# A selective state space layer with adaptive norms and experts: scans over one state of both batches, and another place for a convolution and the z projections

## What was changed

A unit of drive now holds one state of both batches, contiguous; VectorE makes two scans of 1024 tokens in a step. The decay of each batch's first token is set to zero once, so that the scan starts anew in the second batch, and ScalarE writes the decays of the other 511 tokens of each batch. TensorE makes each unit by 32 matmuls of 32 columns where it made 16 of 64. The second half's convolution moves from behind the sums of step 5 to behind the drives of step 8, and all z projections behind the sums of step 6 (half of them stood behind the drives of step 8). The product for du is one instruction over 1024 tokens, in token order.

```diff
@@ geometry @@
-BANK_T = SEQ // 2
-BLK_B = BANK_T // BLK
-NBLK = CH_B * BLK_B
+NBLK = SEQ // BLK
+BLK_B = NBLK // 2
@@ order of the parts of a turn @@
-           + [(7 + h / 2, f"conv{h}{b}") for h in range(HALVES) for b in range(CH_B)]
-           + [(8 + h / 2, f"z{h}{b}") for h in range(HALVES) for b in range(CH_B)]
+           + [(7 + h, f"conv{h}{b}") for h in range(HALVES) for b in range(CH_B)]
+           + [(8.5, f"z{h}{b}") for h in range(HALVES) for b in range(CH_B)]
@@ GpSimd, once at the start @@
+            pool.memset(decay[:, :, :, :].rearrange("p n s (b t) -> p (n s b) t", b=CH_B)[:, :, 0:1], 0.0
+                        ).then_inc(s_const, 1)
@@ ScalarE, exps @@
+            def later_tokens(a):
+                return a.rearrange("p (b t) -> p b t", b=CH_B)[:, :, 1:SEQ]
...
                 for s in range(2):
-                    last = act.activation(decay[:, DECAY_SLOT[k], s, :], dt[:, half, :], ACT.Exp,
-                                          scale=a_neg[:, half, 2 * pair + s:2 * pair + s + 1])
+                    last = act.activation(later_tokens(decay[:, DECAY_SLOT[k], s, :]), later_tokens(dt[:, half, :]),
+                                          ACT.Exp, scale=a_neg[:, half, 2 * pair + s:2 * pair + s + 1])
@@ VectorE, product @@
-                product_of(j, half, 0)
-                product_of(j, half, 1).then_inc(s_du, 1)
+                dve.tensor_tensor(du[:, :], dt[:, half, :], u[:, parity(j), half, :], ALU.mult).then_inc(s_du, 1)
@@ VectorE, scans @@
-                for b in range(CH_B):
-                    dve.wait_ge(s_drive, 2 * step + b + 1)
-                    if b and known(step, 1):
-                        dve.wait_ge(s_decay, 1)
-                    pairs = drive[:, b, :].rearrange("p (t s) -> p t s", s=2)
-                    t0 = slice(b * SEQ, (b + 1) * SEQ)
-                    for s in range(2):
-                        last = dve.tensor_tensor_scan(h[:, k % H_RING, s, t0], decay[:, DECAY_SLOT[k], s, t0],
-                                                      pairs[:, :, s], 0.0, ALU.mult, ALU.add)
-                    last.then_inc(s_scan, 1)
+                for s in range(2):
+                    dve.wait_ge(s_drive, 2 * step + s + 1)
+                    dve.tensor_tensor_scan(h[:, k % H_RING, s, :], decay[:, DECAY_SLOT[k], s, :], drive[:, s, :], 0.0,
+                                           ALU.mult, ALU.add).then_inc(s_scan, 1)
@@ TensorE, prepare_part @@
-                if k in (7, 7.5):
-                    half = int(2 * (k - 7))
+                if k in (7, 8):
+                    half = int(k - 7)
...
-                if k in (8, 8.5):
-                    half = int(2 * (k - 8))
-                    for b in range(CH_B):
-                        dst = claim(banks, f"z{half}{b}", i, j, i - 1)
...
+                if k == 8.5:
+                    for half in range(HALVES):
+                        for b in range(CH_B):
+                            dst = claim(banks, f"z{half}{b}", i, j, i - 1)
...
@@ TensorE, transpose_du @@
-                    pe.wait_ge(s_low_b0 if b == 0 and known(2 * j + half, 1) else s_low, 2 * j + half + 1)
+                    if b == 0 and known(2 * j + half, 1):
+                        pe.wait_ge(s_low_b0, 1)
+                    pe.wait_ge(s_low, 2 * j + half + 1)
@@ TensorE, drives @@
-                for b in range(CH_B):
-                    if known(i * STEPS + k, 1):
-                        pe.wait_ge(s_duT, b + 1)
-                    unit = 2 * (i * STEPS + k) + b
+                if known(i * STEPS + k, 1):
+                    pe.wait_ge(s_duT, 2)
+                for s in range(2):
+                    unit = 2 * (i * STEPS + k) + s
                     if not known(unit, 2):
                         pe.wait_ge(s_scan, unit - 1)
 
-                    for n in range(BLK_B):
-                        for q in range(2):
-                            rows, at = slice(q * ROWS, (q + 1) * ROWS), 2 * (q * BANK_T + n * BLK)
-                            last = pe.matmul(drive[:, b, at:at + 2 * BLK], duT[rows, half, b * BLK_B + n, :],
-                                             diag[rows, pair, b * BLK_B + n, :], start=True, stop=True)
+                    for n in range(NBLK):
+                        for b in range(CH_B):
+                            rows, at = slice(b * ROWS, (b + 1) * ROWS), b * SEQ + n * BLK
+                            states = diag[rows, pair, n, :].rearrange("p (t s) -> p t s", s=2)
+                            last = pe.matmul(drive[:, s, at:at + BLK], duT[rows, half, n, :], states[:, :, s],
+                                             start=True, stop=True)
                     last.then_inc(s_drive, 1)
```

More of the change, by code:

```diff
@@ L270, in adaln_block @@
         s_cond, s_vecb = sem("s_cond"), sem("s_vecb")
-        s_xn_b1, s_soft_b0, s_log_b0, s_log1p_b0, s_dt_b0, s_du_b0, s_high_b0, s_low_b0, s_decay_b0 = (
+        s_xn_b1, s_soft_b0, s_log_b0, s_log1p_b0, s_dt_b0, s_du_b0, s_high_b0, s_low_b0 = (
             sem(n) for n in ("s_xn_b1", "s_soft_b0", "s_log_b0", "s_log1p_b0", "s_dt_b0", "s_du_b0", "s_high_b0",
-                             "s_low_b0", "s_decay_b0"))
+                             "s_low_b0"))
         s_csilu, s_mod, s_modsb, s_rows = sem("s_csilu"), sem("s_mod"), sem("s_modsb"), sem("s_rows")
@@ L388, in adaln_block @@
         block = ctx.enter_context(nc.Block())
-        N_WEIGHTS, N_CONST, LINKS = 7, 23, 12
+        N_WEIGHTS, N_CONST, LINKS = 7, 24, 12
         @block.sync
@@ L667, in exps @@
                     act.wait_ge(s_aneg, 1)
-                    for b, (dt_done, done) in enumerate(((s_dt_b0, s_decay_b0), (s_dt, s_decay))):
-                        t0 = slice(b * SEQ, (b + 1) * SEQ)
+                    for b, dt_done in enumerate((s_dt_b0, s_dt)):
+                        t1 = slice(b * SEQ + 1, (b + 1) * SEQ)
                         act.wait_ge(dt_done, 1)
                         for s in range(2):
-                            last = act.activation(decay[:, 0, s, t0], dt[:, 0, t0], ACT.Exp, scale=a_neg[:, 0, s:s + 1])
-                        last.then_inc(done, 1)
+                            last = act.activation(decay[:, 0, s, t1], dt[:, 0, t1], ACT.Exp, scale=a_neg[:, 0, s:s + 1])
+                    last.then_inc(s_decay, 1)
                     return
@@ L732, in high_part @@
                         act.wait_ge(du_done, 1)
-                        act.copy(du_parts[:, b * BLK_B:(b + 1) * BLK_B, :, 0, :], du[:, b * SEQ:(b + 1) * SEQ].rearrange(
-                            "p (k q t) -> p k q t", q=2, t=BLK)).then_inc(done, 1)
+                        act.copy(du_parts[:, :, b, 0, :], du[:, b * SEQ:(b + 1) * SEQ].rearrange("p (k t) -> p k t", t=BLK)
+                                 ).then_inc(done, 1)
                     return
                 act.wait_ge(s_du, n + 1)
-                act.copy(du_parts[:, :, :, 0, :], du[:, :].rearrange("p (k q t) -> p k q t", q=2, t=BLK)).then_inc(s_high, 1)
+                act.copy(du_parts[:, :, :, 0, :], du[:, :].rearrange("p (b k t) -> p k b t", b=CH_B, t=BLK)).then_inc(s_high, 1)
             def copy_duT(j, half, banks):
@@ L976, in product_of @@
                 t0 = slice(b * SEQ, (b + 1) * SEQ)
[L977 to L980, removed]
+                return dve.tensor_tensor(du[:, t0], dt[:, half, t0], u[:, parity(j), half, t0], ALU.mult)
             def softplus(j, half):
@@ L1017, in low_part @@
                     for b, (high, done) in enumerate(((s_high_b0, s_low_b0), (s_high, s_low))):
-                        blocks = slice(b * BLK_B, (b + 1) * BLK_B)
                         dve.wait_ge(high, 1)
-                        dve.tensor_tensor(du_parts[:, blocks, :, 1, :], du[:, b * SEQ:(b + 1) * SEQ].rearrange(
-                            "p (k q t) -> p k q t", q=2, t=BLK), du_parts[:, blocks, :, 0, :], ALU.subtract).then_inc(done, 1)
+                        dve.tensor_tensor(du_parts[:, :, b, 1, :], du[:, b * SEQ:(b + 1) * SEQ].rearrange(
+                            "p (k t) -> p k t", t=BLK), du_parts[:, :, b, 0, :], ALU.subtract).then_inc(done, 1)
                     return
                 dve.wait_ge(s_high, 2 * j + half + 1)
-                dve.tensor_tensor(du_parts[:, :, :, 1, :], du[:, :].rearrange("p (k q t) -> p k q t", q=2, t=BLK),
+                dve.tensor_tensor(du_parts[:, :, :, 1, :], du[:, :].rearrange("p (b k t) -> p k b t", b=CH_B, t=BLK),
                                   du_parts[:, :, :, 0, :], ALU.subtract).then_inc(s_low, 1)
@@ L1139, in scans @@
                 step = i * STEPS + k
-                dve.wait_ge(s_decay_b0 if known(step, 1) else s_decay, step + 1)
+                dve.wait_ge(s_decay, step + 1)
                 if not known(step, H_RING):
                     dve.wait_ge(s_sum, step - H_RING + 1)
-                for b in range(CH_B):
-                    dve.wait_ge(s_drive, 2 * step + b + 1)
-                    if b and known(step, 1):
```

(27 more changed lines are left out.)

## The computation

```python
# x: 16 batches x 512 tokens x 128; 256 inner channels, 16 states
x_in, z = split(layernorm_mod(x) @ in_proj_w.T)
x_conv = silu(causal_depthwise_conv(x_in) + conv_b)
dt_raw, B, C = split(x_conv @ x_proj_w.T)
delta = softplus(dt_raw @ dt_proj_w.T + dt_proj_b)
A = -exp(A_log)
for t in tokens:                                # one recurrence per channel and state
    h = exp(delta[t] * A) * h + (delta[t] * x_conv[t]) * B[t]
    y[t] = sum over states of h * C[t]
out = ((y + x_conv * D_skip) * silu(z)) @ out_proj_w.T
x = x + ga * out
x = x + gb * top1_expert_ffn(layernorm_mod2(x)) # 8 experts, squared relu
```

## Baseline

| what | before |
|---|---|
| median of 3 runs | 1031.34 us (1030.41 to 1032.14) |
| profiled execution, its own time | 1032.69 us |
| its span | 1030.9 us |
| VectorE (DVE) busy | 900.0 us, 87% |
| TensorE (PE) busy | 740.9 us, 72% |
| ScalarE (ACT) busy | 674.6 us, 65% |
| GpSimd (POOL) busy | 675.2 us, 65% |
| chain that ended last: DVE, PE, issue | 50%, 22%, 14% |
| one turn, 441 to 544 us: DVE, PE, POOL, ACT busy | 98.91, 72.88, 77.20, 76.49 us |
| its granted TensorE clock | 0.86 |

### One profiled run, no edit

The page is one execution under the profiler, slowest core; times in us unless marked ns, Lnnn a source line. Parts: engine busy times, 40 slices in busy tenths (PEclk is TensorE's granted clock), DMA queues, the critical chain, the costliest instruction groups (busy, mean ns, idle before and its releaser), DMA issues.

```text
span 1030.9 us, 25089 instructions
## 1 busy us (share of the span) xinstructions
PE 740.9 (72%) x9094; PEld 633.2 (61%) x9124; DVE 900.0 (87%) x1380; ACT 674.6 (65%) x948; POOL 675.2 (65%) x291
## 2 busy tenths in 40 slices
PE   5377658667868686767767775877675751899995
PEld 2265556566557556655656565766564731899995
DVE  3799999999999999999999999999999944477774
ACT  7867678966887587768776877687653230454542
POOL 1177677666976696679667966886587353265765
PEclk9578889986997798889788987888796765899998
DMA  2401220141224113401431142114101726444542
GB/s 68 166 22 43 83 63 22 36 152 42 68 77 162 36 40 103 141 29 56 121 106 37 49 145 82 45 41 164 62 24 40 212 98 203 123 140 130 142 133 67
DMA packets 77438, 92.11 MB, mean 89 GB/s; under 512 B 8016, under 2 KB 62624, under 8 KB 77344
## 3 DMA queue, kind: packets, MB, share of 16 engines
q1 hardware_dynamic: 70944, 73.38, 23.5%
q0 software_dynamic: 6400, 17.34, 4.6%
HBM read 65.74 MB, written 20.76 MB: 84 GB/s over the span
## 4 chain that ended last, share of the span: by engine, by line
DVE 50%; PE 22%; issue 14%; ACT 6%; DMA 3%; POOL 2%; DVEq 1%; SPq 1%; ACTq 0%; POOLq 0%
DVE h L1150 39%; PE drive L1515 6%; PE y L1528 6%; PE y L1454 4%; DVE late_w L965 3%; PE side L1312 2%; DVE e_dt L998 2%; ACT decay L678 2%; POOL sorted_d L558 1%; DMA h<-mod_rows_d 1%; PE drive L1435 1%; DVE du_parts L1024 1%; DVE dt L1003 1%; PE side L1503 1%; ACT u L772 1%
## 5 line engine op out<-in xcount | busy, mean ns | idle before, releaser
L606 POOL TENSOR_TENSOR h<-h,c_rep 128x2048 f32<-128x2048 f32 x125 | 510.6, 4085 | 245.0 <-DVE h L1150 75.2
L1150 DVE TENSOR_TENSOR_SCAN h<-decay,drive 128x512 f32<-128x512 f32 x512 | 580.7, 1200 | 23.1 <-PE drive L1435 20.8
L678 ACT ACTIVATE decay<-dt,a_neg 128x1024 f32<-128x1024 bf16 x254 | 276.8, 1144 | 66.6 <-DVE h L1150 66.4
L1454 PE MATMUL y<-ident_f,h 128*128 128x128 f32 x2048 | 306.9, 314 | 3.6 <-POOL h L606 2.6
L1454 PEld LDWEIGHTS y<-ident_f,h 128*128 128x128 f32 x2048 | 282.8, 166 | 13.1 <-issue 4.1
L1435 PE MATMUL drive<-late_w,duT 64*128 64x64 bf16 x4096 | 109.6, 201 | 158.7 <-DVE h L1150 154.2
L1435 PEld LDWEIGHTS drive<-late_w,duT 64*128 64x128 bf16 x4096 | 82.2, 101 | 201.0 <-DVE h L1150 161.5
L628 POOL DMA_INDIRECT out<-h2T,ids x72 | 86.4, 1200 | 67.0 <-DVE h2T L1250 50.5
L558 POOL DMA_INDIRECT sorted_d<-h,slot_i x64 | 68.2, 1066 | 36.4 <-DMA h<-mod_rows_d 13.7
L902 ACT ACTIVATE u<-drive 128x512 f32<-128x512 f32 x72 | 42.7, 593 | 64.4 <-PE drive L1515 63.6
L1515 PE MATMUL drive<-decay,c_rep 128*128 128x128 f32 x576 | 69.5, 280 | 0.7 <-ACT decay L893 0.7
(11 more groups left out here) (167 smaller groups left out, 875.8 us busy)
## 6 DMA issues: line engine op xcount, KB each, us to landing
c_rep<-c_rows_d SPq DMA_DIRECT2D x64, 512.0 KB, 7.8
decay<-sorted_d SPq DMA_DIRECT2D x72, 128.0 KB
decay<-sorted_d SPq DMA_DIRECT2D x72, 64.5 KB
x_sb<-x_in SPq DMA_DIRECT2D x9, 512.0 KB, 4.0
x<-x_in SPq DMA_DIRECT2D x8, 512.0 KB, 5.9
h<-x SPq DMA_DIRECT2D x8, 512.0 KB, 3.5
h<-mod_rows_d SPq DMA_DIRECT2D x16, 256.0 KB, 11.2
late_w<-w_fc_in SPq DMA_DIRECT2D x8, 256.0 KB, 5.5
```

The source lines that it names most:

```text
L606: pool.tensor_tensor(hk, hk, c_rep[:, pair, :, :], ALU.mult).then_inc(s_hc, 1)
L678: last = act.activation(decay[:, DECAY_SLOT[k], s, :], dt[:, half, :], ACT.Exp, scale=a_neg[:, half, 2 * pair + s:2 * pair + s + 1])
L1150: last = dve.tensor_tensor_scan(h[:, k % H_RING, s, t0], decay[:, DECAY_SLOT[k], s, t0], pairs[:, :, s], 0.0, ALU.mult, ALU.add)
L1454: last = pe.matmul(y[:, b, q * P:(q + 1) * P], h[:, k % H_RING, s, t0:t0 + P], ident_f[:, :], start=first and q == 0, stop=final and q == ...
```

## Forecast, written ahead of the run

The prediction took VectorE to bound the scan stage and summed 1031 - 20 (fewer scans) - 15 (convolution's wait) + 9 (charges) = 1005 us, between 993 and 1019, with chance 0.91 of being faster.

## Timing with the edit

The kernel now needs 0.92% more time.

The changed kernel takes 1040.54 us (1038.23 to 1043.76, 4 runs) against 1031.2 us before (1030.41 to 1032.14): ratio 1.0092, 95% interval 1.0064 to 1.0121. It is slower by 0.9%, and its runs spread over 5.5 us where those of before spread over 1.7. The profiled execution took 1038.23 us, its span is 1036.5 us. The forecast was 1005 us.

A forecast was written before the change was run, and what follows sets the result against it.

The forecast's parts named there:

- VectorE bounds the scan stage: From about 40 to 822 us VectorE is busy some 99 of every 103 us, mostly with scans.
- Fewer, longer scans save about 20 us: VectorE's scans: 256 of 1024 elements replace 512 of 512, so fixed cost is paid less; up to 24.6 us, taken as 20.
- The convolution behind the drive of step 8 saves about 15 us: TensorE's order: the second convolution no longer delays step 8's scan, 2.14 us late; about 15 us over seven chunks.
- Doubled drive matmuls, the later z and the later start cost 9 us together: Charge of 9 us: twice the drive matmuls, less room before step 10's decay, first scan waiting about 1 us for both batches.
- The way it could end slower: a 32-column matmul that costs well over a 64-column one: TensorE, near full in low-clock stretches, would be late with most drives; near 1040 us; chance of slower 0.06.

## Looking back

### Why the prediction was wrong

The measured outcome, 0.9% slower (1040.5 us against 1031.2; ratio 1.0092, interval 1.0064 to 1.0121), has one main cause: the drives' doubled instructions make TensorE's program outrun its supply. The program comes in packets of 256 instructions over a DMA queue of its own, named "instruction". The page of before shows 75 of its packets, that of after 107. In after TensorE stops inside units of drives for 7.4, 5.9 and 3.2 us where it waits for no other engine, each time until 1.4 to 1.5 us after the end of the next instruction packet. Over 20 us that reach into one of these stops (490 to 510) the DMA queues move other loads and the spreading of C, the 512 KB transfers that copy rows of C to all partitions, but no instruction packet. With the spreading of C cut down to 32 elements a partition and the program left as long, the changed kernel took 1017.5 us; with the spreading whole and the drives made by half as many matmuls it took 1018.7 us. The kernel before gained nothing when its own spreading was cut down (ratio 0.9998), and lost 1.6% when nothing but its drive matmuls were split in two. So the loss is (1.0092 - 0.9866) x 1031 = 23 us, and it needs both: the longer program and the transfers that its blocks wait behind. Which DMA ring or engine holds a block back was not measured.

The Trainium skill, page "Runtime: NRT & Kernel Launch", section "Instruction fetch mechanics", says that an engine's program is refilled in blocks of 16 KiB, 256 instructions, over a DMA queue of its own sequencer, and calls the cost mostly hidden. The trace agrees on the block (16.4 KB a packet, 8192 further instructions in 32 further packets) and not on the hiding: 23.0 us of TensorE's waits for its drives have no releaser in after.

Point by point:

- *VectorE bounds the scan stage.* Right for the kernel before. In after VectorE's share of the chain that ended last falls from 50% to 30%, and that of "issue", time in which an engine waits for nothing in the trace, rises from 14% to 20%: where TensorE lacks its program, VectorE no longer sets the time.
- *Fewer, longer scans save about 20 us.* The term was too large. The scan row fell from 580.7 to 569.1 us, 11.6 us. The forecast drew the price of an element from a 64-element scan that reads SBUF, 2.03 ns. By the busy time of one scan, 2223 ns at 1024 elements and 1134 at 512, it is 1089 / 512 = 2.13 ns, so that less was left as fixed cost: 45 ns were saved for each pair of scans, where the forecast's 20 us meant 78. Whether the memory, the length or the new layout of the drives makes the difference was not measured.
- *The convolution behind the drive of step 8 saves about 15 us.* The wait did go: with nothing changed but the order of convolution and z, VectorE's waits for drives fell from 20.8 to 5.5 us, as forecast. But that kernel won only 0.7% (1025.8 us against 1033.2 on the same chip), about half. The step that failed is that a wait removed on VectorE is kept: with VectorE 2 us earlier, GpSimd's multiply of step 9 is still running when VectorE's shift (a step of a layernorm, 8 elements a partition) comes after the scan of step 10, and the shift lasts until that multiply ends, 1.9 us in each of five turns, 9.6 us. Before, the multiply had ended 0.2 us ahead of the shift. Of the 15.3 us this leaves 5.7, and 7.5 were won; the rest of the account is open.
- *Doubled drive matmuls, the later z and the later start cost 9 us together.* This is the step that turned the sign. The forecast counted a matmul's time, "at worst a step adds that much again", 0.64 us, to be covered by TensorE's idle time. It did not count instructions as bytes that must arrive. The time was indeed nearly covered: VectorE's waits for drives are 10.1 us with the program as long but the transfers of C small, and 8.8 with half as many drive matmuls. The supply of instructions, which the forecast left out, cost 23 us. The first scan started 1.0 us later, as forecast, and z was no burden: the changed kernel waited 0.7 us in all for decays.
- *The way it could end slower: a 32-column matmul that costs well over a 64-column one.* The time named, 1040 us, is what came, but by luck: at a granted clock of 1.00 a step's 64 matmuls of 32 columns ran in 0.97 us where 32 of 64 columns took 0.64, so a narrow matmul cost less than a wide one, and the loss came another way.

The measured 9 us can be shared out by the ratios to before: the order -7; scans, the product and the first start together -7 (the 1.34% that the changed kernel won with few drive instructions, less the order's 0.70%); the longer program +23. These are differences of successive kernels, so they add up to the measured +9 by the way they are taken, and the sum is no further test.

### What to carry to other kernels

Count the instructions of an engine's program as traffic: when a change doubles small matmuls, look at the packets of the instruction queue and at where large transfers run, and look for idle time marked "issue" in the middle of a run of matmuls that wait for nothing. Before counting a removed wait as won, ask which other engine used that wait to catch up, and whether the next instruction of the bounding engine shares something with it. The cost of an element is best taken from instructions of the same kind, memory and length as those that change.

### What the runs showed of the hardware that was not expected

A block of TensorE's program can be late by several us when tensor transfers are under way: in after the three longest stops inside units of drives are 3.2 to 7.4 us, in the kernel before with split matmuls 1.5 to 3.5, and there are none when the transfers of C are small. A shorter program is not quite safe: with half as many drive matmuls and GpSimd's scatters moved to earlier steps, which took 1015.1 us, there is one such stop of 1.6 us, at the end of a pause of 28 us in the packets.

VectorE's scalar_tensor_tensor on 8 elements, with both inputs in SBUF, takes 0.14 to 0.17 us alone and up to 8.3 us when it starts beside GpSimd's multiplies of two SBUF tensors: it ends within 0.1 us of a multiply's end, in the longest case behind two of them. The Trainium skill, page "SBUF — State Buffer", section "Who interferes with whom", says that a VectorE instruction with two SBUF inputs contends with a GpSimd instruction that reads SBUF and that the order of issue decides which of them is blocked. The five shifts of 1.7 to 1.9 us in after agree, each behind one multiply that began before it. The sixth, of 7.7 us, agrees in part: it also outlasted a second multiply, which began 3.6 us after it.
